# Attention residual added by VectorE from PSUM, shorter roots, and another order of calls

**Profile.** How to read it: one execution, slowest core, us unless ns; L and a number is a source line. 1 busy time by engine, 2 the same in 40 slices (tenths; PEclk the granted TensorE clock), 3 DMA queues, 4 the chain that set the end, 5 groups by cost and what they waited for, 6 DMA issues and landing times.

```text
span 613.2 us, 14464 instructions; the slowest of 8 cores (611.2 to 613.2 us)
## 1 busy us (share of the span) xinstructions
PE 537.0 (88%) x5113; PEld 355.9 (58%) x5122; DVE 477.4 (78%) x1262; ACT 433.9 (71%) x850; POOL 368.8 (60%) x471
## 2 busy tenths in 40 slices
PE   8777899889889988988987888988898899889886
PEld 4335575557556755755743645755665566557554
DVE  2578889888988888896346788898889888888962
ACT  1136877787787778776855558778777877787772
POOL 6258558656855865683032665685577559557750
PEclk9898999999999999999999989999999999999999
DMA  8601022031021120210301310130320221100000
GB/s 251 219 1 69 2 83 92 3 105 69 17 91 69 71 86 20 71 70 2 105 25 46 106 67 3 71 106 1 106 71 2 105 71 70 37 2 2 1 7 4
DMA packets 6407, 36.78 MB, mean 60 GB/s; under 512 B 704, under 2 KB 1216, under 8 KB 2880
## 3 DMA queue, kind: packets, MB, share of 16 engines
q1 hardware_dynamic: 6336, 35.86, 17.0%
HBM read 35.73 MB, written 0.13 MB: 58 GB/s over the span
## 4 chain that ended last, share of the span: by engine, by line
PE 48%; POOL 14%; DVE 14%; ACT 13%; issue 8%; POOLq 0%; ACTq 0%; DVEq 0%
PE tp L460 7%; PE pj L445 7%; POOL dense L1237 7%; PE sc L486 5%; PE pj L432 5%; PE mm L541 5%; POOL rot L1250 4%; ACT L736 4%; ACT pr L736 4%; PE mm L555 3%; DVE sums L1020 3%; DVE turned L997 3%; PE pv L518 2%; POOL rot L1259 2%; DVE prT L1042 2%
## 5 line engine op out<-in xcount | busy, mean ns | idle before, releaser
L1224 POOL TENSOR_TENSOR pr<-pr,rs 128x512 f32<-128x512 f32 x52 | 54.1, 1042 | 186.7 <-DVE rs L1034 186.7
L432 PE MATMUL pj<-attn_w,x_in 128*128 128x512 f32 x192 | 107.9, 650 | 47.4 <-DVE turned L997 27.1
L1250 POOL TENSOR_TENSOR rot<-turned 128x512 f32<-128x512 f32 x96 | 121.1, 1272 | 14.7 <-DVE turned L997 11.6
L997 DVE TENSOR_TENSOR turned<-pj,tabs 128x1024 f32<-128x1024 f32 x96 | 116.3, 1211 | 5.1 <-ACT sq L705 3.6
L1259 POOL TENSOR_TENSOR rot<-rot,rn 128x512 f32<-128x512 f32 x96 | 99.0, 1042 | 10.9 <-DVE rn L858 8.1
L1237 POOL COPY dense<-prT 32x256 f32<-32x256 f32 x208 | 81.8, 393 | 10.6 <-DVE prT L1042 1.0
L432 PEld LDWEIGHTS pj<-attn_w,x_in 128*128 128x128 f32 x192 | 29.5, 192 | 95.9 <-DVE turned L997 50.9
L705 ACT ACTIVATE sq<-pj 128x512 f32<-128x512 f32 x96 | 57.4, 598 | 26.2 <-PE pj L432 25.0
L748 ACT ACTIVATE dense<-prT 32x256 f32<-32x256 f32 x156 | 64.7, 415 | 6.4 <-DVE prT L1042 4.5
L728 ACT ACTIVATE kT<-tp 64x512 f32<-64x512 f32 x104 | 61.3, 589 | 7.4 <-PE tp L460 6.2
L460 PE MATMUL tp<-early_sb,rot 128*128 128x128 f32 x416 | 61.9, 276 | 4.9 <-POOL rot L1259 4.9
(11 more groups left out here) (158 smaller groups left out, 971.9 us busy)
## 6 DMA issues: line engine op xcount, KB each, us to landing
attn_w<-attn_w SPq DMA_DIRECT2D x26, 1024.0 KB, 6.0
ffn_w<-ffn_w SPq DMA_DIRECT2D x12, 533.0 KB, 3.8
late_sb<-late SPq DMA_DIRECT2D x1, 1131.5 KB, 9.1
late_sb<-late SPq DMA_DIRECT2D x1, 416.0 KB, 6.2
early_sb<-early SPq DMA_DIRECT2D x1, 193.0 KB, 3.1
early_sb<-early SPq DMA_DIRECT2D x1, 128.0 KB, 2.8
out<-out_sb SPq DMA_DIRECT2D x2, 64.0 KB, 1.6
```

The source lines that it names most:

```text
L432: pe.matmul(pj[j % 2][:, :], x, w_qk(layer)[:, j * 512:(j + 1) * 512], start=True, stop=True).then_inc(pj_filled, 1)
L997: dve.tensor_tensor(turned[:, j, :, :].rearrange("p k (h c) -> p k h c", c=DH), by_head(pj[j % 2][:, :]).unsqueeze(1).to_broadcast([128, 2 ...
L1250: pool.tensor_tensor(dst, by_cos, by_sin[:, :, ::-1, :], ALU.add).then_inc(added, 1)
```

**Timings so far.**

| what | value |
|---|---|
| time, median of 3 runs | 614.52 us (614.37 to 615.95) |
| profiled execution's span, slowest core | 613.2 us |
| spans of the 8 cores | 611.2 to 613.2 us |
| granted TensorE clock, by core | 0.992 to 0.997 |
| TensorE (PE) busy | 537.0 us, 88% |
| VectorE (DVE) busy | 477.4 us, 78% |
| ScalarE (ACT) busy | 433.9 us, 71% |
| GpSimd (POOL) busy | 368.8 us, 60% |

**Computes.**

```python
def _L0_ffn_ref(x, ...):
    for i in range(6):
        x = attn_layer(shift_tokens(x), Wqkv[i], q_scale[i], k_scale[i], Wo[i]) + x
        x = ffn_layer(shift_tokens(x), ln_g[i], ln_b[i], W1[i], b1[i], W2[i], b2[i]) + x
    return x
# attn_layer: q, k of 16 heads of 64 are divided by their norms (at least 1e-12),
#   scaled and rotated; windows of 32 attend to themselves and the window before
# ffn_layer: (x - mean) / sqrt(var + 1e-5) * g + b, then a * gelu(gate) @ W2 + b2

x = L0_attn_a_x                                        # (8, 256, 128)
x = x + _L0_attn_a_ref(_layernorm(x, axis=-1), ...)    # causal linear attention
x = x + _L0_ffn_ref(_layernorm(x, axis=-1), ...)
x = x + _L0_attn_b_ref(_layernorm(x, axis=-1), ...)    # windowed softmax attention with gates
x = x + _L0_ffn_ref(_layernorm(x, axis=-1), ...)       # the same weights again
```

**Patch.** The sum of attention output and residual is formed by VectorE (`set_mid`: output in PSUM plus `x_in`) and no longer by identity matmuls on TensorE with a copy by ScalarE. The FFN's norm root becomes ScalarE's Ln, then Exp, then one Newton step of two instructions on VectorE; it was six instructions on VectorE. The heads' roots take two quadratics, 8 instructions for 9. ScalarE's function tables are loaded at written places, twice a unit. The loops list the calls in another order; in GpSimd's the cyclic order of the calls stays, and only the place where the loop begins moves, so its hunk is left out, as are declarations.

```diff
 ROOT_BY = -256.0 / 3.0
+LOG_ROOT_BY = 2.0 ** 16
 NEWTON_LESS, CUBIC_LESS, CUBIC_MORE = 3.0, 40.0 / 3.0, 80.0
...
 QK_ROOT_BY = 3.6488199433015676
-QUARTIC = (-5.145508540303612, 10.804835347675473, -11.99754891588518, 8.987042049548803)
-LN_STEPS, QK_STEPS = 6, 9
+QUADRATICS = (-4.242019997233308, 5.265411826272353), (-0.9034885430702934, 1.7068070544277125)
 BOTH_STEPS = 8
...
             def norm_spread(name):
-                pe.wait_ge(rstd_steps, LN_STEPS * (NORM_AT[name] + 1))
-                pe.matmul(pv_spread, rstd[:, 0:1].to_broadcast([128, 128]), spreader, start=True,
-                          stop=True).then_inc(spread_done, 1)
+                pe.wait_ge(rstd_steps, STEPS_TO[NORM_AT[name] + 1])
+                pe.matmul(pv_spread, rstd[:, 0:1].to_broadcast([128, 128]),
+                          ln_spreader if name[0] == "ffn" else spreader, start=True, stop=True).then_inc(spread_done, 1)
...
                     else:
                         pe.wait_ge(stack_done, 2 * (2 * TILES - 1))
-                    if is_ffn(m):
-                        add_to_y(x_in, m % TILES)
                 for c in range(4 * b, 4 * b + 4):
-                    last = pe.matmul(mm_y, w_o(layer)[:, c, :], oT[:, c, :], start=(c == 0 and not is_ffn(m)),
+                    last = pe.matmul(mm_y, w_o(layer)[:, c, :], oT[:, c, :], start=(c == 0),
                                      stop=(c == HP - 1), skip_group_check=True)
...
             for step in STEPS:
-                project_qk(step - 2, 1)
-                project_qk(step - 2, 2)
-                values(step - 3, 0)
-                project_qk(step - 2, 3)
-                values(step - 3, 1)
-                out_proj(step - 3, 0)
-                out_proj(step - 3, 1)
-                transpose_qk(step - 2, 0)
-                transpose_qk(step - 2, 1)
-                mid_centre(step - 3)
-                scores_mask(step - 2, 1)
-                project_v(step - 2, 0)
-                mid_var(step - 3)
-                scores_mask(step - 2, 0)
-                transpose_qk(step - 2, 2)
-                project_v(step - 2, 1)
-                mid_spread(step - 3)
-                scores(step - 2, 0)
-                ffn_hidden(step - 3, 1)
-                transpose_qk(step - 2, 3)
-                ffn_hidden(step - 3, 0)
-                scores(step - 2, 1)
-                ffn_out(step - 3)
-                between_stacks(step - 3, 0)
-                between_stacks(step - 3, 1)
-                between_stacks(step - 3, 2)
                 between_stacks(step - 3, 3)
-                project_qk(step - 1, 0)
+                project_qk(step - 1, 2)
+                values(step - 2, 0)
+                project_qk(step - 1, 3)
+                values(step - 2, 1)
+                out_proj(step - 2, 0)
+                out_proj(step - 2, 1)
+                transpose_qk(step - 1, 0)
+                transpose_qk(step - 1, 1)
+                mid_centre(step - 2)
+                project_v(step - 1, 0)
+                mid_var(step - 2)
+                scores_mask(step - 1, 0)
+                transpose_qk(step - 1, 2)
+                project_v(step - 1, 1)
+                mid_spread(step - 2)
+                scores(step - 1, 0)
+                ffn_hidden(step - 2, 1)
+                transpose_qk(step - 1, 3)
+                ffn_hidden(step - 2, 0)
+                scores_mask(step - 1, 1)
+                scores(step - 1, 1)
+                ffn_out(step - 2)
+                between_stacks(step - 2, 0)
+                between_stacks(step - 2, 1)
+                between_stacks(step - 2, 2)
+                project_qk(step, 0)
+                project_qk(step, 1)
...
             @for_units(FFN_UNITS)
-            def set_mid(m):
-                f = ffn_unit(m)
-                act.wait_ge(wo_done, m + 1)
-
-                if f:
-                    act.wait_ge(cen_filled, NORM_AT[("ffn", FFN_UNITS[f - 1])] + 1)
-                for dst, y in zip(halves(x_mid, m % TILES), both(mm_y)):
-                    act.activation(dst, y, ACT.Copy).then_inc(mid_set, 1)
-
-            @for_units(FFN_UNITS)
             def set_next(m):
...
                 act.activation(ge[:, n % TILES, :], gz[:, :], ACT.Exp, scale=-1.0).then_inc(g_exped, 1)
+            act.preload_act_table_set(EXP_SET)
             square_both(0)
...
             @for_units(FFN_UNITS)
+            def gelu_tables(m):
+                act.preload_act_table_set(GELU_SET)
+
+            @for_units(FFN_UNITS)
+            def exp_tables(m):
+                act.preload_act_table_set(EXP_SET)
+
+            @for_units(FFN_UNITS)
             def mid_squares(m):
                 square_centred(("ffn", m))
+
+            @for_units(FFN_UNITS)
+            def mid_log(m):
+                act.wait_ge(var_done, NORM_AT[("ffn", m)] + 1)
+                act.activation(log_var[:, :], pv_var, ACT.Ln, scale=LOG_ROOT_BY ** -2).then_inc(log_set, 1)
+
+            @for_units(FFN_UNITS)
+            def mid_guess(m):
+                act.wait_ge(log_set, ffn_unit(m) + 1)
+                wait(act, spread_done, NORM_AT[("ffn", m)])
+                act.activation(rstd[:, :], log_var[:, :], ACT.Exp, scale=-0.5).then_inc(root_guessed, 1)
...
             for step in STEPS:
-                gelu(step - 3, 1)
-                gelu(step - 3, 2)
-                exps(step - 2, 0)
-                set_next(step - 3)
-                between_stacks(step - 3, 0)
-                exps(step - 2, 1)
-                take_v(step - 2, 1)
-                take_qk(step - 1, 0)
-                take_squares(step - 1, 0)
-                place_before(step - 2, 0)
-                take_squares(step - 1, 1)
-                take_qk(step - 1, 1)
-                place_before(step - 2, 1)
-                take_squares(step - 1, 2)
-                outputs(step - 2, 0)
-                between_stacks(step - 3, 1)
-                take_squares(step - 1, 3)
-                take_qk(step - 1, 2)
-                outputs(step - 2, 1)
-                take_qk(step - 1, 3)
-                set_mid(step - 2)
-                drain_qk(step - 1, 0)
-                mid_squares(step - 2)
                 drain_qk(step - 1, 1)
+                mid_log(step - 2)
+                mid_guess(step - 2)
                 drain_qk(step - 1, 2)
                 take_v(step - 1, 0)
+                take_v(step - 1, 1)
+                gelu_tables(step - 2)
                 gelu(step - 2, 0)
                 drain_qk(step - 1, 3)
+                gelu(step - 2, 1)
+                gelu(step - 2, 2)
+                exp_tables(step - 2)
+                exps(step - 1, 0)
+                set_next(step - 2)
+                between_stacks(step - 2, 0)
+                exps(step - 1, 1)
+                take_squares(step, 0)
+                take_qk(step, 0)
+                place_before(step - 1, 0)
+                take_qk(step, 1)
+                take_squares(step, 1)
+                take_squares(step, 2)
+                place_before(step - 1, 1)
+                outputs(step - 1, 0)
+                between_stacks(step - 2, 1)
+                take_squares(step, 3)
+                take_qk(step, 2)
+                outputs(step - 1, 1)
+                take_qk(step, 3)
+                drain_qk(step, 0)
+                mid_squares(step - 1)
...
             def norm_root(name):
-                for i in range(LN_STEPS):
+                for i in range(ROOT_STEPS):
                     norm_root_step(name, i)
...
                     dve.tensor_scalar(x, ssq[:, H * g:H * (g + 1)], 1e-24, None, ALU.max).then_inc(steps, 1)
                     return
-                dve.wait_ge(steps, QK_STEPS * r + i)
+                dve.wait_ge(steps, QK_STEPS * r + (i if i not in (5, 6) else i - 1))
                 if i == 1:
...
                     guess(x, y).then_inc(steps, 1)
                 elif i == 2:
-                    dve.tensor_tensor(gg, x, y, ALU.mult).then_inc(steps, 1)
+                    dve.tensor_tensor(u, x, y, ALU.mult).then_inc(steps, 1)
                 elif i == 3:
-                    dve.tensor_tensor(t, gg, y, ALU.mult).then_inc(steps, 1)
+                    dve.tensor_tensor(t, u, y, ALU.mult).then_inc(steps, 1)
                 elif i == 4:
-                    dve.tensor_scalar(u, t, QUARTIC[0], None, ALU.add).then_inc(steps, 1)
+                    add_mul(t, b0, t, u).then_inc(steps, 1)
                 elif i == 5:
-                    dve.tensor_tensor(u, u, t, ALU.mult).then_inc(steps, 1)
-                elif i < 8:
-                    horner(u, QUARTIC[i - 5], t, (u, gg)[i - 6]).then_inc(steps, 1)
+                    add_mul(t, b1, t, w).then_inc(steps, 1)
+                elif i == 6:
+                    add_mul(u, c0, y, v).then_inc(steps, 1)
                 else:
-                    horner(gg, QUARTIC[3], y, y).then_inc(steps, 1)
+                    add_mul(w, c1, v, y).then_inc(steps, 1)
...
```

(121 more changed lines are left out.)

**Outcome.** Slower: a run takes 3.6% more time than it did.

The changed kernel takes 637.56 us (636.68 to 637.74), the kernel before 614.97 us (614.37 to 615.95): ratio 1.0361, 95% interval 1.0347 to 1.0376. It is 22.6 us slower, outside the predicted range.

A forecast was written before the change was run, and what follows sets the result against it. It took a ring through all engines, not TensorE alone, as the bound. Terms -0.1 - 0.1 + 0.1 + 0.2 = +0.1 us a unit, 2.4 us in 24 units, less about 0.4 us: +2 us, 616.5 us; range 608 to 622 us.

The forecast's parts named there:

- VectorE sheds one root step of 0.17 us in each of two groups: In VectorE's heads' roots: one 0.17 us step fewer per group; root gaps in the first group counted as -0.1 us a unit.
- the four dropped norm steps: In the FFN's norm root on VectorE: dropping them lies beside TensorE's own queue and brings nearly nothing.
- under 0.1 us a unit of TensorE's residual would count: Attention's residual matmuls leave TensorE: of 0.44 us a unit, under 0.1 us counts, as the third transpose already follows GpSimd.
- the moved mask costs 0.2 us a unit: Second score bank's mask, moved to just ahead of the second scores, delays the FFN's last matmuls by about 0.2 us.
- the change as a whole about cancels: Over the whole kernel: gains and losses sum to +0.1 us a unit, about +2 us in all, 616.5 us.
- slower was the likelier side: For the whole kernel: slower by over 0.3% had chance 0.43, faster by over 0.3% 0.35, within 0.3% 0.22.

**Why the prediction was wrong.**

**The main cause: some of VectorE's root instructions came to take both inputs from SBUF, and such an instruction stands until GpSimd's running add has ended.** The change placed the heads' variable and the norm's intermediate in SBUF, where the kernel before had both in PSUM. In the changed kernel, instructions on 16 columns or fewer with both inputs in SBUF took means of 630, 336 and 902 ns, where the same operation with one PSUM operand took 174 or 158 ns. Those that began while an add of GpSimd ran ended with it: 22 of 24 norm roots 14 to 17 ns after the add, and the first product in 46 of 48 pairs 38 to 44 ns after it. Where GpSimd was idle, they took 159 to 182 ns. With one operand of each back in PSUM, and everything else of the change kept (from here on the mended kernel), the kernel took 614.98 us against 615.12 us before, ratio 1.0000 (0.9991 to 1.0010). All of the 22.6 us is this. The heads' roots carry nearly all: with their variable alone also written to PSUM, the kernel took 617.25 us, 20.3 us less, because GpSimd itself waits for them: 8.1 us in the whole run before, 29.8 us in the changed kernel, 8.4 us with this edit. With the norm's intermediate alone in PSUM it took 636.1 us for 637.6, though that instruction was the longest; after the heads' mend, the norm's brings another 2.3 us. In the other direction, one tensor of the heads' roots moved from PSUM to SBUF in the kernel before, in the old order of calls, made it 6.4% slower.

The Trainium skill, page "SBUF — State Buffer", section "Who interferes with whom", states this rule: VectorE and GpSimd share one pair of SBUF ports, a VectorE instruction with two SBUF inputs contends with a GpSimd instruction that reads SBUF, and the later one blocks until the first has ended. This case's trace agrees: a root ended at 241.67 us behind a GpSimd add that ended at 241.66. The page also names `tensor_scalar`, which has one tensor input, among the operations that can enter a mode that uses both port pairs and so contend, where their operands meet its conditions. The trace agrees here too: with such an instruction from SBUF to SBUF in the kernel before, it shows 969 ns for 174 ns, and the kernel took 653.6 us.

Point by point:

- **"VectorE sheds one root step of 0.17 us in each of two groups"** is the step that failed. It counted instructions and carried over 0.17 us, which was measured with a PSUM operand. The change makes `rn_t` and `nvt` SBUF tensors; the prediction never asked where operands lie. In place of -0.17 us per group, the two products of a group gained 0.9 us (2 x (630 - 178) ns) and 0.3 us (2 x (336 - 178) ns), and GpSimd waited 0.60 us for each group.
- **That the four dropped norm steps bring nearly nothing** was not run by itself, but fits: 0.74 us a unit of VectorE's time on this root (902 - 158 ns, 17.8 us in all) moved the kernel by 1.5 us, within the noise, and by 2.3 us where the heads' roots were mended.
- **That under 0.1 us a unit of TensorE's residual would count** was mis-sized: with the residual back on TensorE the mended kernel took 619.75 us for 614.98; by the ratios it measures 0.84%, 5.2 us, 0.21 us a unit. In a unit of a sequence's first tile, such as the one the estimate was read from, it is hidden (21.23 us a unit and 21.24). In one of the second tile it counts with 0.36 us. The step missed what the change itself ties together: VectorE's two adds wait for the output projection and stand amid the heads' roots, so a later projection makes GpSimd's third multiply wait 0.85 us for the roots in place of 0.49. If the other units do the same, that is 4.4 us of the 5.2 (an estimate, 12 x 0.36 + 12 x 0.01).
- **That the moved mask costs 0.2 us a unit** had the right sign and twice the size: with the mask put back, the mended kernel took 612.24 us, which is 2.3 us less by the ratios, 0.1 us a unit.
- **That the change as a whole about cancels** (+2 us by the sum): the mended kernel is at 0.0 us, with two root instructions a unit more than the sum counted. The balance is not fully taken apart. The residual off TensorE is worth 5.2 us in the new order and the moved mask costs 2.3 us; the adds amid the heads' roots, the extra root instructions and the other places in the order were not run alone, and must cost the rest if the terms add up.
- **That slower was the likelier side** came true by luck: the terms behind it are worth nothing in the mended kernel, and the loss came from a wait that was not among them.

**What to carry to other kernels.**

Where GpSimd and VectorE work at the same time, the place of each VectorE operand is part of its cost: here one input in PSUM kept a 16-column instruction at 0.17 us, while two inputs in SBUF made it as long as what was left of GpSimd's add. Such a wait is booked as busy time, so look for it as a group whose mean far exceeds its minimum. And read the slack of a stage from every kind of unit, and in the order of calls as it will be: here alternate units had 0 and 0.36 us of the same work on the path, by a wait that the new order brought.

**What the runs showed of the hardware.**

- The wait for GpSimd stands inside the duration of the VectorE instruction (1006 ns as a rule, 159 ns at the least), with no idle time and no releaser.
- A one-input TENSOR_SCALAR of 16 fp32 columns from SBUF to SBUF is held as well: 969 ns on average, against 174 ns with its input in PSUM.
- VectorE's TENSOR_REDUCE of 512 fp32 columns, SBUF to SBUF, was not held: in the changed kernel it took 643 to 686 ns each of 96 times, although GpSimd was at work when 69 of them began.
- GpSimd's own instructions did not become longer in the changed kernel: the adds took 1271 ns on average after 1272 before (1283 ns at the most in both), the multiplies 1042 ns in both. In these runs it was VectorE that stood.
